# Attention of a four-layer kernel: two groups of four heads in one output bank, Q and K split in one pass

**Profiler page.** The page is one execution under the profiler, slowest core; times in us unless marked ns, Lnnn a source line. Parts: engine busy times, 40 slices in busy tenths (PEclk is TensorE's granted clock), DMA queues, the critical chain, the costliest instruction groups (busy, mean ns, idle before and its releaser), DMA issues. The chain is left out here.

```text
span 1271.2 us, 27145 instructions
## 1 busy us (share of the span) xinstructions
PE 1153.3 (91%) x9434; PEld 829.7 (65%) x9434; DVE 905.4 (71%) x2795; ACT 674.7 (53%) x1088; POOL 746.5 (59%) x908
## 2 busy tenths in 40 slices
PE   3954999999999997999999998999869899889994
PEld 2642555555555546999999896777647677667773
DVE  8986888888888854666666663888765478874442
ACT  4931877777777773444444343555432255553341
...
GB/s 328 349 1 180 23 27 27 25 25 23 28 28 27 25 32 44 69 72 69 67 73 67 67 63 106 67 53 65 116 106 245 140 41 61 87 193 93 76 54 31
DMA packets 96816, 104.04 MB, mean 82 GB/s; under 512 B 12812, under 2 KB 84300, under 8 KB 96588
## 3 DMA queue, kind: packets, MB, share of 16 engines
...
q10 hardware_dynamic: 956, 0.98, 0.2%
...
## 5 line engine op out<-in xcount | busy, mean ns | idle before, releaser
L829 ACT ACTIVATE probs<-ps 128x1024 f32<-128x1024 f32 x256 | 255.1, 1025 | 76.7 <-PE ps L739 76.7
L1148 POOL DMA_INDIRECT y<-slot_y,where x144 | 150.9, 1048 | 144.8 <-DVE slot_y L1129 121.3
L1037 POOL DMA_INDIRECT slots<-rowbuf,slots x192 | 194.3, 1012 | 67.4 <-issue 42.5
L1216 ACT ACTIVATE slot_h<-ps,own 128x256 f32<-128x256 f32 x288 | 120.3, 470 | 152.7 <-PE ps L1180 151.0
L1180 PE MATMUL ps<-slot_x,own 128*128 128x256 f32 x576 | 139.6, 386 | 4.2 <-DVE slot_x L1118 3.5
L1192 PEld LDWEIGHTS ps<-own,slot_h 128*128 128x128 f32 x1152 | 139.7, 192 | 4.0 <-ACT slot_h L1216 0.4
L1192 PE MATMUL ps<-own,slot_h 128*128 128x128 f32 x1152 | 140.2, 275 | 0.0
L755 PE MATMUL ps<-probs,vext 128*32 128x256 f32 x2048 | 137.4, 386 | 0.0
L1697 ACT ACTIVATE h<-ps,packs 128x512 f32<-128x512 f32 x128 | 85.5, 685 | 86.0 <-PE ps L1525 83.5
L1525 PE MATMUL ps<-xT,packs 128*128 128x512 f32 x256 | 119.7, 605 | 10.7 <-ACT h L1697 10.7
L1180 PEld LDWEIGHTS ps<-slot_x,own 128*128 128x128 f32 x576 | 104.6, 192 | 20.6 <-DVE slot_x L1118 9.1
...
## 6 DMA issues: line engine op xcount, KB each, us to landing
...
```

The costliest lines, as they stand in the source:

```text
L829: act.activation(probs[:, p % 4, :, :, :].rearrange("p j k t -> p j (k t)"), ps[:, 2 * (p % 2):2 * (p % 2) + 2, :], ACT.Exp, scale=DK ** - ...
L1037: return pool.indirect_dma_start(m["slot_dram"][layer], bass.IndirectOffsetOnAxis(ap=where, axis=0), m["rowbuf"][:, tile, :], None)
L1148: pool.indirect_dma_start(m["y_dram"][layer], bass.IndirectOffsetOnAxis(ap=where[:, j, h:h + 1], axis=0), y[:, j, h, :], None).then_inc(se ...
L1216: ins = act.activation(hidden[:, j % 2, k, :], ps[:, 2 * (j % 2) + k // 2, (k % 2) * LOT:(k % 2) * LOT + LOT], act_func, bias=own[:, j, P_ ...
```

**Timings so far.**

| | us |
|---|---|
| median of the timed runs (3) | 1275.22 |
| lowest, highest | 1275.15, 1275.36 |
| span of the profiled execution | 1271.2 |
| PE, DVE busy in it | 1153.3, 905.4 |
| ACT, POOL busy in it | 674.7, 746.5 |
| first PE matmul and last DVE addition of the attention stage | 102.18, 484.08 |

**Task.**

```python
Q = proj(Wq, bq); K = proj(Wk, bk); V = proj(Wv, bv)          # (B, H, T, 8)
Qn = Q / jnp.maximum(jnp.linalg.norm(Q, axis=-1, keepdims=True), EPS)
Kn = K / jnp.maximum(jnp.linalg.norm(K, axis=-1, keepdims=True), EPS)
scores = jnp.einsum('bhqd,bhkd->bhqk', Qn, Kn) / jnp.sqrt(jnp.float32(dk))
attn = jax.nn.softmax(scores, axis=-1)
head_outs = jnp.einsum('bhqk,bhkd->bhqd', attn, V)
...
head_outs = head_outs * (gate_static * gate_dynamic)
out = head_outs.transpose(0, 2, 1, 3).reshape(B, T, D)
return out @ Wo.T + bo
```

**Patch.** Two groups of heads, even ones and odd ones, now share a bank. `vext` is laid out so that an even head's 32 columns hold V in columns 0 to 7 and the one in column 8, and an odd head's in columns 9 to 16 and 17 (`SUMS` = 9); the rest are zeros. `weigh(b, 2 pair)` starts the accumulation of bank PV[pair] (6 or 7, 256 columns used), and `weigh(b, 2 pair + 1)` adds to it: the matmuls are as many and as wide as before. `take_out` copies 128x256, `turn_out` makes four transposes instead of eight, into one bank OUT, and `normalise` works on all of it in two instructions instead of four. The mix goes to the right half of OUT. The heads' order in the weights of Q and K is permuted on the host (`in_pairs`) to suit.

Q and K lie together in one `stack`, and are split once: one cast, one subtraction, then two fp16 copies (`double`) of the halves to the other two places, the second in reverse order of the halves. The orders of PE's and DVE's bodies are written anew.

```diff
-    OUT0, IN, PV, OUT1 = 4, 5, 6, 7
+    OUT, IN, PV = 4, 5, (6, 7)
+    VB = 4 * H * VW // 2
...
             def weigh(b, g):
+                pair, odd = divmod(g, 2)
                 pe.wait_ge(sem["probs"], b * PAIRS + 2 * g + 2)
                 if g == 0:
                     pe.wait_ge(sem["v_taken"], b + 1)
-                    if b:
-                        pe.wait_ge(sem["oT_ready"], 2 * b)
-                if g == 2:
-                    pe.wait_ge(sem["oT_ready"], 2 * b + 1)
+                if b and not odd:
+                    pe.wait_ge(sem["oT_ready"], 2 * b - 1 + pair)
                 for kt in range(2):
                     for r in range(4):
-                        ins = pe.matmul(ps[32 * r:32 * r + 32, PV, (g % 2) * T:(g % 2) * T + T],
-                                        vext[:, b % 2, kt, 4 * g + r, :],
+                        first = b % 2 * VB + ((odd * 2 + kt) * 8 + pair * 4 + r) * VW
+                        ins = pe.matmul(ps[32 * r:32 * r + 32, PV[pair], 0:T],
+                                        vext[:, first:first + VW],
                                         probs[:, (2 * g + r // 2) % 4, r % 2, kt, :],
-                                        start=(kt == 0), stop=(kt == 1), tile_position=(0, 32 * r),
-                                        skip_group_check=True)
+                                        start=(kt == 0 and odd == 0), stop=(kt == 1 and odd == 1),
+                                        tile_position=(0, 32 * r), skip_group_check=True)
...
                 for t in range(2):
-                    for g in range(4):
-                        ins = pe.transpose(ps[:, (OUT0, OUT1)[t], P * g:P * g + P], oT[:, g, P * t:P * t + P], ident)
+                    for pair in range(2):
+                        first = (2 * t + pair) * P
+                        ins = pe.transpose(ps[:, OUT, first:first + P], oT[:, pair, P * t:P * t + P], ident)
...
-            def take_out(b, half):
-                dve.wait_ge(sem["pv"], b * QUADS + 2 * half + 2)
+            def take_out(b, pair):
+                dve.wait_ge(sem["pv"], b * QUADS + 2 * pair + 2)
                 if b:
                     dve.wait_ge(sem["out_turned"], b)
-                dve.tensor_copy(oT[:, 2 * half:2 * half + 2, :], ps[:, PV, :].rearrange(
-                    "p (g t) -> p g t", t=T)).then_inc(sem["oT_ready"], 1)
+                dve.tensor_copy(oT[:, pair, :], ps[:, PV[pair], 0:T]).then_inc(sem["oT_ready"], 1)
...
-                for s, high, low, wide in halves():
-                    ins = dve.tensor_copy(s[:, :, high, :], wide)
-                ins.then_inc(sem["highs"], 1)
+                dve.tensor_copy(heads[:, :, 0, :], unit_rows).then_inc(sem["highs"], 1)
...
-                for s, high, low, wide in halves():
-                    ins = dve.tensor_tensor(s[:, :, low, :], wide, s[:, :, 0:1, :].broadcast_to([P, H, 2, DK]),
-                                            ALU.subtract)
-                ins.then_inc(sem["stacked"], 1)
+                dve.tensor_tensor(heads[:, :, 1, :], unit_rows, heads[:, :, 0, :], ALU.subtract)\
+                   .then_inc(sem["lows"], 1)
+
+            def double(b):
+                dve.wait_ge(sem["lows"], b + 1)
+                dve.tensor_copy(stack[:, 0, :, 2:4, :], stack[:, 0, :, 0:2, :])
+                dve.tensor_copy(stack[:, 1, :, 2:4, :], stack[:, 1, :, 1::-1, :]).then_inc(sem["stacked"], 1)
...
             def body(b):
                 if has(b - 1):
                     take_out(b - 1, 1)
                 if has(b + 1):
-                    cut_low(b + 1)
+                    double(b + 1)
                 if has(b + 3):
                     take_qk(b + 3)
...
```

139 lines of the change are left out of this document (70 added, 69 removed).

**Effect.** Change in run time: -1.5%.

| | before | changed kernel |
|---|---|---|
| median of the timed runs, us | 1275.29 (4 runs) | **1256.74** (4 runs) |
| lowest, highest | 1275.15, 1275.84 | 1253.65, 1259.26 |
| ratio, 95% interval | | 0.985, 0.9835 to 0.9866 |
| profiled execution: its time, its span | 1273.1, 1271.2 | 1259.26, 1257.4 |
| last addition of the attention stage ends | 484.08 | 466.97 |

What follows compares the result with a forecast made beforehand. PE was taken to bound the attention stage: 27 bodies x 0.405 = 10.9, + 1.9 + 1.0 - 0.5 = 13.3 us less, span 1271.2 to 1257.9, plus 4.0 around it: 1262 us, range 1258.5 to 1269.

Steps and rivals of the forecast that it cites:

- The bound, and where to look: Attention stage: PE has no pause in a steady body of 11.19 us, so work taken from PE shortens the body.
- Four transposes, -0.515: PE, output transposes: four of eight fp32 transposes (1.03 us together) go, saving 0.515 us a body.
- The small wait, -0.07: PE, output transposes: their wait of some 0.07 us a body for DVE's copy of the last output half goes.
- The new order, +0.18: PE: score 2 now waits for the first exponent, starting 1.51 us after scores 0 and 1; +0.18 us a body.
- A steady body: 10.605 + 0.18 = 10.785 us: Attention stage: PE's floor of 10.605 us plus the exponent wait of 0.18 gives 10.785 us a body, 0.405 less.
- V, TQ and the other waits at nothing: PE: V's projection (0.1 to 0.2 us to spare), Q's turn and the other reordered pieces don't wait; costed at nothing.
- DVE: DVE in a body: net -1.4 us, from about 9.3 to 7.9 of 10.8, 73%; fp16 copies 0.4 each.
- rival (c): The two fp16 copies on DVE and POOL lock each other out, POOL needs 11.9 us a body: 1286, chance 0.05.
- GpSimd settles within 5.8 us of lag: POOL's Newton steps slide along DVE's order and settle within 5.8 us, where stretching is 0.75 us or less.
- Rival (a): POOL keeps 11.19 us a body and DVE's `unit` comes to wait; 5.3 us less gain, 1267.3, chance 0.10.
- The ends, +1.9, +1.0, -0.5: Attention stage: last bodies gain 1.9 us, the tail chain 1.0, the start loses 0.5 net waiting for the first exponent.
- What surrounds the span, +4.0: Whole kernel: the median of timed runs, 1275.2, lies 4.0 us above the profiled span; added to the forecast span.

Runs made afterwards that it cites:

- e2_eight: Changed kernel with its four output transposes made twice, so eight again, in the new place and order; 1265.34 us, ratio 0.9925.
- e10_both_old: Changed kernel with the order of the kernel before on both PE and DVE; four transposes, shared bank and single split stay; 1255.89 us, ratio 0.9856.
- e7_split_only: Kernel before with only the changed kernel's single splitting of Q and K, doubled by fp16 copies; 1271.77 us, ratio 0.9967.
- undisturbed execution: Profiled execution of the changed kernel's second measurement, same code, bodies of 10.375 us throughout; 1249.11 us, span 1247.2.

**Why the prediction was too high.**

- **The bound, and where to look.** Right: PE's own work paces the stage, and what left PE shortened the body.
- **Four transposes, -0.515.** Mechanism right, size -0.44 by e2_eight (0.11 each) and by e10_both_old (1.03 to 0.59): the prediction halved TO, but a part of the 1.03 is paid once, for the change from narrow to full-width work and back.
- **The small wait, -0.07.** Right (e7_split_only, body 11.12).
- **The new order, +0.18.** Right: S01 to S2 is 1.51. **But the prediction's step "A steady body: 10.605 + 0.18 = 10.785 us" is the one that failed**: it let every moved piece keep the duration that it had between narrow pieces. TQ 0.55 to 0.46, TK 0.55 to 0.46, TN 0.37 to 0.32, V 0.64 to 0.55, M 0.65 to 0.54, TO 0.53 where 0.515 was taken: 0.41 a body, 11.1 us in 27 bodies, by the order alone. The earlier trace rows couldn't show it, since in that order no two full-width pieces stand side by side; a rival for it ought to have reached below 1257.
- **V, TQ and the other waits at nothing.** Right: from 300 to 400 us, beside S2's known wait, the table of waits has three QKs with 0.7 us in all for PE. The thin cover of V (0.1 us) held.
- **DVE.** 9.35 us busy a body before, 8.49 after (84.87 in ten), where 9.3 and 7.9 were forecast: 82% of the body, not 73%. The instructions' own durations fell by 1.3 as forecast (1.4), but fewer, longer instructions overlap less, and so the occupied time fell by 0.86. The fp16 copies are 0.34 and 0.36 us on the mean there, 0.31 and 0.34 in the undisturbed execution (0.4 taken). Timeline, DVE and POOL, changed kernel, the copies beside a scatter in two bodies:

```profile
280.94 0.96 POOL L1039 DMA_INDIRECT slots<-rowbuf,slots  x1 [0.30 <-ACT probs L833]
```

```profile
281.12 0.28 DVE L948 COPY stack<-stack 128x512 f16<-128x512 f16 x1
281.32 0.68 DVE L949 COPY stack<-stack 128x512 f16<-128x512 f16 x1
...
408.24 0.48 DVE L949 COPY stack<-stack 128x512 f16<-128x512 f16 x1
```

  The second copy ends 0.10 us behind the scatter's end in both (281.90 and 282.00; 407.31 + 1.31 = 408.62 and 408.72), so DVE is the one held up there, by up to 0.4 us. The rule of the Trainium skill (SBUF — State Buffer, SBUF: two separate sides), that the later one waits, fits the second copy. It fits the first less well, which also started beside the scatter and took its bare 0.28; at 291.49 and 301.87 both copies did, so a scatter holds a copy up for a part of its length only. Nor do say which of the two waits, as the prediction took it: the product that was stretched had started 0.01 us ahead of `unit`. The copies didn't hold GpSimd in full, and rival (c), 1286, didn't come.
- **GpSimd settles within 5.8 us of lag.** Right in an undisturbed execution: the slack falls by 5.4 us, from 6.4 to 1.0. What the prediction lacked is that the place has only 1.0 us of slack, and that the limit behind it is a place of its own with a longer period, 10.72. Rival (a) had the right engine and the wrong size, 11.19.
- **The ends, +1.9, +1.0, -0.5.** In the last copy's chain, 462.74 to 466.97 is 4.23 us against 5.54 in the earlier trace rows: 1.3 where 1.0 was forecast. From S2 of batch 28 to the last copy the undisturbed execution takes 38.7 us and before 41.4: 2.8 where 1.9 was forecast, with the neighbours in it. The start was mis-sized: S01 of batch 1 comes at 134.06, before at 132.31, 1.75 us lost instead of 0.5. TQ of batch 0 does start earlier, by 1.1 us, and S2 of batch 0 waits 1.11 us for its exponent, the forecast's 1.0. But PE works at the 1.2 GHz level there, and it stays at it some 3 us longer, which the forecast had at nothing. The same microsecond, before and in the undisturbed execution, clock third from the right:

```profile
127.00:128.00 1.00, 1.00 (x18) 0.63 (x16) 0.97 (x2) 1.00 (x2) 0.70 (x2) 1.00 0.00 0
127.00:128.00 1.00, 1.00 (x12) 0.20 (x4) 0.92 (x2) 0.38 (x1) 0.70 (x2) 0.50 0.18 63
```

- **What surrounds the span, +4.0.** Mis-sized. It is 1.9; the profiled execution of before was a run of 1273.1, 2.1 below the median. The same 2.1 stood in the sum as if the changed kernel would have it too; its profiled execution was the slowest of four, 2.5 above their median. With 0.5 in the spans, these are the 5.3 us between 1262 and 1256.74.

The sum with what was measured. Attention stage: 13.3 forecast; with 11.1 from the neighbours 24.4, and 25.2 are found in the undisturbed execution (485.0 to 459.8): 22.2 from S01 of batch 1 to that of batch 28, 4.8 behind it, 1.75 lost ahead of it. In the execution at the limit 17.1 are left: 8.1 given back, 6.9 of it at the stop. The expert stage, untouched, took 3.5 us more in that one. So the span of 1257.4, half a microsecond from the forecast's 1257.9, is luck: three errors that cancel, +11.1, -8.1 and -3.5.
